# First iteration's setup: FFN weight quantisation in three parts, query and key halves apart, low half of W1 on VectorE

## The edit

The quantisation of the FFN weights is cut into three parts at other places of the list: part 0 (block maximum and scale) behind `norm 0`, part 1 (reciprocal, scaling, exponent mask) behind the first `ctx_split`, part 2 (rounding and scaling back) behind `v0`. It no longer waits for the low half of the query and key weights. Query and key weights are staged in two tiles with semaphores of their own; the query weights lie in `s1` instead of `ot`, and GpSimd forms their low half only behind the first quantised activations. The low half of W1 is formed by VectorE behind `turn 2` instead of by GpSimd in `w1_split`.

```diff
@@ -65,20 +65,21 @@
     def v1(*halves):
         return [("A", "v1", divmod(i, 2)) for i in halves]
 
-    def setup(*names):
-        return [("S", name, ()) for name in names]
+    def setup(name, *args):
+        return [("S", name, args)]
 
     last = EXPERTS * FC + 1 - TAIL
-    s = a("norm", 0) + setup("m_split") + tail(last, TAIL) + a("turn", 0)
-    s += b("out", 0) + a("q0") + [("C", "last_y", ())] + a("ctx_split") + b("out", 1) + setup("qkv_split") + a("s0") + a("v0")
-    s += v1(0, 1, 2) + b("norm3") + a("pt0") + v1(3) + a("k1", 0) + setup("quant_w") + a("pv0") + v1(4, 5)
+    s = a("norm", 0) + setup("m_split") + setup("quant_w", 0) + tail(last, TAIL) + a("turn", 0)
+    s += b("out", 0) + a("q0") + [("C", "last_y", ())] + a("ctx_split") + b("out", 1)
+    s += setup("quant_w", 1) + setup("qkv_split") + a("s0") + a("v0") + setup("quant_w", 2)
+    s += v1(0, 1, 2) + b("norm3") + a("pt0") + v1(3) + a("k1", 0) + a("pv0") + v1(4, 5)
     s += b("turn3") + v1(6, 7) + a("k1", 1) + a("k1", 2) + a("k1", 3) + b("logits")
     s += a("norm", 1) + a("quant1") + b("route") + experts(FILL[0])
-    s += setup("ffn_weights", "consts") + a("turn", 1) + experts(FILL[1])
+    s += setup("ffn_weights") + setup("consts") + a("turn", 1) + experts(FILL[1])
     s += a("gate_up", 0) + a("ffn", 0) + experts(FILL[2]) + a("gate_up", 1) + experts(FILL[3])
     s += a("ffn", 1) + a("hqt", 0) + a("hqt", 1) + experts(FILL[4]) + a("down", 0) + a("down", 1) + experts(FILL[5])
     s += a("hqt", 2) + a("hqt", 3) + experts(FILL[6]) + a("down", 2) + a("down", 3) + setup("w1_split")
-    s += a("norm", 2) + experts(FILL[7]) + a("turn", 2) + experts(FILL[8])
+    s += a("norm", 2) + experts(FILL[7]) + a("turn", 2) + setup("w1_low") + experts(FILL[8])
     s += a("q1", 0) + a("q1", 1) + a("s1", 0) + a("soft_in", 0) + a("exp1", 0) + a("q1", 2) + experts(FILL[9])
     s += a("s1", 1) + a("soft_in", 1) + a("soft_out", 0) + experts(FILL[10]) + a("exp1", 1)
     for hp in range(PAIRS):
...
...
@@ -324,7 +325,7 @@
 
             return v.unsqueeze(1).to_broadcast([P, k, v.shape[1]])
 
-        stage_qk, stage_v = ot_flat[:, 0:2 * INNER], v1[:, TILES - 1, :]
+        stage_k, stage_q, stage_v = ot_flat[:, 0:INNER], flat(s1[:, :, :])[:, 0:INNER], v1[:, TILES - 1, :]
         stage_w1 = setup_area[:, :]
         QW = 3 * IPAD
         wq_raw, wq_tmp1, wq_tmp2 = (setup_area[:, i * QW:(i + 1) * QW] for i in range(3))
@@ -357,8 +358,8 @@
             sp.dma_start(mask1_u[:, :], mask1_g[0].partition_broadcast(P)).then_inc(mask1_loaded.semaphore, 16)
             sp.dma_start(wv0[:, :], wv0_t).then_inc(wv0_loaded.semaphore, 16)
             sp.dma_start(stage_v, wkv1_t[:, INNER:2 * INNER]).then_inc(v_loaded.semaphore, 16)
-            sp.dma_start(stage_qk[:, INNER:2 * INNER], wkv1_t[:, 0:INNER]).then_inc(qk_loaded.semaphore, 16)
-            sp.dma_start(stage_qk[:, 0:INNER], wq1_t).then_inc(qk_loaded.semaphore, 16)
+            sp.dma_start(stage_k, wkv1_t[:, 0:INNER]).then_inc(k_loaded.semaphore, 16)
+            sp.dma_start(stage_q, wq1_t).then_inc(q_loaded.semaphore, 16)
             for dst, src in consts:
                 sp.dma_start(dst, src).then_inc(const_loaded.semaphore, 16)
             sp.wait_ge(gu_done.semaphore, 1)
@@ -410,16 +411,17 @@
 
             def qkv_split(g):
                 pool.wait_ge(qkv_hi_done.semaphore, 2)
-                pool.tensor_tensor(w_qkv_lo[:, 0:2 * INNER], stage_qk,
-                                   w_qkv_hi[:, 0:2 * INNER].bitcast(F32), ALU.subtract).then_inc(qk_lo_done.semaphore, 1)
+                pool.tensor_tensor(w_qkv_lo[:, INNER:2 * INNER], stage_k, w_qkv_hi[:, INNER:2 * INNER].bitcast(F32),
+                                   ALU.subtract).then_inc(k_lo_done.semaphore, 1)
+
+            def ffn_weights(g):
+                pool.wait_ge(qkv_hi_done.semaphore, 3)
+                pool.wait_ge(xq_done.semaphore, xq_done.at(g, 1))
+                pool.tensor_tensor(w_qkv_lo[:, 0:INNER], stage_q, w_qkv_hi[:, 0:INNER].bitcast(F32),
+                                   ALU.subtract).then_inc(q_lo_done.semaphore, 1)
 
             def consts_wait(g):
                 pool.wait_ge(const_loaded.semaphore, const_loaded.at(0, len(consts)))
-
-            def w1_split(g):
-                pool.wait_ge(w1_hi_done.semaphore, 1)
-                pool.tensor_tensor(w1_lo[:, :], stage_w1, w1_hi[:, :].bitcast(F32), ALU.subtract)\
-                    .then_inc(w1_lo_done.semaphore, 1)
 
             def down(g, t):
                 if t == TILES - 1:
@@ -464,7 +466,7 @@
             def area_free(g):
                 pool.wait_ge(w1_lo_done.semaphore, 1)
 
-            run({"qkv_split": qkv_split, "consts": consts_wait, "w1_split": w1_split, "down": down, "ctx_split": ctx_split,
+            run({"qkv_split": qkv_split, "ffn_weights": ffn_weights, "consts": consts_wait, "down": down, "ctx_split": ctx_split,
                  "turn3": turn3, "expert": expert, "last_y": last_y, "area_free": area_free}, pool)
 
         @block.scalar
@@ -488,8 +490,10 @@
                 act.wait_ge(v_loaded.semaphore, v_loaded.at(0, 1))
                 keep(w_qkv_hi[:, 2 * INNER:3 * INNER], stage_v)\
                     .then_inc(qkv_hi_done.semaphore, 1)
-                act.wait_ge(qk_loaded.semaphore, qk_loaded.at(0, 2))
-                keep(w_qkv_hi[:, 0:2 * INNER], stage_qk).then_inc(qkv_hi_done.semaphore, 1)
+                act.wait_ge(k_loaded.semaphore, k_loaded.at(0, 1))
+                keep(w_qkv_hi[:, INNER:2 * INNER], stage_k).then_inc(qkv_hi_done.semaphore, 1)
+                act.wait_ge(q_loaded.semaphore, q_loaded.at(0, 1))
+                keep(w_qkv_hi[:, 0:INNER], stage_q).then_inc(qkv_hi_done.semaphore, 1)
 
             def consts_wait(g):
                 act.wait_ge(const_loaded.semaphore, const_loaded.at(0, len(consts)))
@@ -581,7 +585,7 @@
 
                 return dve.tensor_tensor(dst, src, hi.bitcast(F32), ALU.subtract)
 
-            def quantise(step, g, first, v, t1, t2):
+            def quantise(step, g, first, v, t1, t2, part=None):
 
 
                 def done(i, instruction):
@@ -589,17 +593,17 @@
                     dve.wait_ge(step.semaphore, step.at(g, first + i))
 
                 sc, rs = scale[:, 0:v.shape[1]], rscale[:, 0:v.shape[1]]
-                done(1, dve.tensor_reduce(sc, v, AX, ALU.max, apply_absolute_value=True))
-                done(2, dve.tensor_scalar(sc, sc, 1.0 / 6.0, 1e-12, ALU.mult, ALU.max))
-                done(3, dve.reciprocal(rs, sc))
-
-                done(4, dve.scalar_tensor_tensor(t1, v, 1.0 - 2.0 ** -22, wide(rs, BLOCK), ALU.mult, ALU.mult))
-
-
-                done(5, dve.tensor_scalar(t2.bitcast(I32), t1.bitcast(I32), 0x7F800000, None, ALU.bitwise_and))
-                done(6, dve.tensor_scalar(t2, t2, 1.0, 1.5 * 2.0 ** 22, ALU.max, ALU.mult))
-                done(7, dve.tensor_tensor(t1, t1, t2, ALU.add))
-                done(8, dve.tensor_tensor(t1, t1, t2, ALU.subtract))
+                if part in (None, 0):
+                    done(1, dve.tensor_reduce(sc, v, AX, ALU.max, apply_absolute_value=True))
+                    done(2, dve.tensor_scalar(sc, sc, 1.0 / 6.0, 1e-12, ALU.mult, ALU.max))
+                if part in (None, 1):
+                    done(3, dve.reciprocal(rs, sc))
+                    done(4, dve.scalar_tensor_tensor(t1, v, 1.0 - 2.0 ** -22, wide(rs, BLOCK), ALU.mult, ALU.mult))
+                    done(5, dve.tensor_scalar(t2.bitcast(I32), t1.bitcast(I32), 0x7F800000, None, ALU.bitwise_and))
+                if part in (None, 2):
+                    done(6, dve.tensor_scalar(t2, t2, 1.0, 1.5 * 2.0 ** 22, ALU.max, ALU.mult))
+                    done(7, dve.tensor_tensor(t1, t1, t2, ALU.add))
+                    done(8, dve.tensor_tensor(t1, t1, t2, ALU.subtract))
                 return lambda out_v, b: dve.tensor_tensor(out_v, t1[:, b, :], wide(sc[:, b], BLOCK), ALU.mult)
 
             def blocks(v):
@@ -609,12 +613,12 @@
                 dve.wait_ge(m_hi_done.semaphore, 1)
                 low(m_lo[:, :], ybank[:, 1, 0:D], m_hi[:, :]).then_inc(m_done.semaphore, 1)
 
-            def quant_w(g):
-
-                dve.wait_ge(qk_lo_done.semaphore, 1)
-                dve.wait_ge(wffn_loaded.semaphore, wffn_loaded.at(0, 5))
-                scaled = quantise(wq_step, 0, 0, blocks(wq_raw), blocks(wq_tmp1), blocks(wq_tmp2))
-                scaled(blocks(wq_raw), slice(0, QW // BLOCK)).then_inc(wq_step.semaphore, 1)
+            def quant_w(g, part):
+                if part == 0:
+                    dve.wait_ge(wffn_loaded.semaphore, wffn_loaded.at(0, 5))
+                scaled = quantise(wq_step, 0, 0, blocks(wq_raw), blocks(wq_tmp1), blocks(wq_tmp2), part)
+                if part == 2:
+                    scaled(blocks(wq_raw), slice(0, QW // BLOCK)).then_inc(wq_step.semaphore, 1)
 
             def ffn_weights(g):
                 dve.wait_ge(wq_kept.semaphore, 1)
@@ -639,6 +643,10 @@
 
```

(19 more changed lines are left out.)

## The computation

```python
x = x + _L0_xattn_ref(_layernorm(x), ctx_1024, ctx_1024, mask_BxSxS2_ff0, Wq, Wk, Wv)      # one head of 128
x = x + _L0_ffn_ref(_layernorm(x), w_gate, w_up, w_down)                                   # silu(gate) * up, fp4 blocks of 16
x = x + _L1_xattn_ref(_layernorm(x), ctx_1024, mask_BxS2_bf1, Wq, Wkv, Wout, b_out)        # 16 heads of 64
x = x + _L1_ffn_ref(_layernorm(x), Wr, br, W1, b1, W2, b2)                                 # 8 experts of 512, entmax gates
...
def fp4_quant_dequant(x):      # of activations and of w_gate, w_up, w_down
    xb = x.reshape(shape[:-1] + (shape[-1] // BLOCK, BLOCK))
    scale = jnp.maximum(jnp.max(jnp.abs(xb), axis=-1, keepdims=True) / 6.0, 1e-12)
    q = _GRID[jnp.searchsorted(_MID, jnp.abs(xb / scale))] * jnp.sign(xb / scale) * scale
```

## Baseline

| | before |
|---|---|
| time, median of 3 runs (lowest to highest) | 1990.82 us (1990.78 to 1991.31) |
| profiled execution: its own time, its span | 1988.87 us, 1987.1 us |
| mean granted TensorE clock, share of full speed | 0.985 |
| busy share of the span: PE, DVE, ACT, POOL | 92%, 71%, 52%, 19% |
| PE busy tenths, slices 1 to 4 of 40 (49.7 us each) | 5, 4, 8, 9 |
| PE busy in 0 to 130 us of the span | 75.0 us |
| PE busy in 70 to 80 us of the span | 0.0 us |

### Profiler output for the unedited kernel

One profiled execution on the slowest core, in us unless ns is written; L12 is line 12 of the kernel. 1 busy time (PEld: TensorE's weight loads), 2 busy tenths in 40 slices (PEclk: granted clock), 3 DMA queues, 4 the chain that ended last, 5 costly groups with the idle time before them and its releaser, 6 DMA issues. The chain is left out here.

```text
span 1987.1 us, 40598 instructions
## 1 busy us (share of the span) xinstructions
PE 1834.8 (92%) x16315; PEld 1607.1 (81%) x16315; DVE 1419.9 (71%) x4046; ACT 1027.5 (52%) x1832; POOL 377.2 (19%) x326
## 2 busy tenths in 40 slices
PE   5489999999999999999999999999999999999988
PEld 4378888888888888888888888888888888878878
DVE  6777777767877777777777777777777777777651
ACT  3264645545564464645546464564645546464543
POOL 2202121131112212121131211212021131211213
PEclk8699999999999999999999999999999999999989
DMA  4000000000000000000000000000000000000000
GB/s 159 25 13 4 2 21 2 21 1 7 15 2 21 1 21 1 2 21 1 21 1 7 16 2 21 1 21 1 2 21 2 21 1 7 16 2 6 1 7 6
DMA packets 33322, 25.97 MB, mean 13 GB/s; under 512 B 10416, under 2 KB 30192, under 8 KB 32880
## 3 DMA queue, kind: packets, MB, share of 16 engines
q1 hardware_dynamic: 33136, 23.38, 3.8%
HBM read 19.18 MB, written 4.19 MB: 12 GB/s over the span
## 5 line engine op out<-in xcount | busy, mean ns | idle before, releaser
L1096 PEld LDWEIGHTS ybank<-w2s,ht 128*128 128x128 f32 x4096 | 534.1, 191 | 54.2 <-issue 8.9
L563 ACT ACTIVATE ht<-hbank,b1s 128x512 f32<-128x512 f32 x512 | 351.7, 687 | 412.9 <-PE hbank L883 408.4
L1096 PE MATMUL ybank<-w2s,ht 128*128 128x128 f32 x4096 | 540.6, 275 | 2.5 <-ACT ht L563 2.5
L449 POOL TENSOR_TENSOR setup_area<-setup_area,gates 128x512 f32<-128x512 f32 x128 | 135.9, 1062 | 1293.3 <-DVE setup_area L858 1293.3
L881 PE MATMUL hbank<-x_hi,w_hi 128*128 128x512 f32 x512 | 241.6, 472 | 0.0
L882 PE MATMUL hbank<-x_lo,w_hi 128*128 128x512 f32 x512 | 203.5, 398 | 0.0
L883 PE MATMUL hbank<-x_hi,w_lo 128*128 128x512 f32 x512 | 202.8, 396 | 0.0
L473 ACT ACTIVATE p1t<-bank 64x512 f32<-64x512 f32 x256 | 151.6, 592 | 78.5 <-PE bank L1042 77.1
L453 POOL TENSOR_TENSOR setup_area<-setup_area 128x512 f32<-128x512 f32 x128 | 163.1, 1274 | 10.0
L776 DVE TENSOR_TENSOR s<-bank,mask_s 128x512 f32<-128x512 f32 x128 | 88.4, 691 | 97.2 <-PE bank L1033 97.2
L1054 PE MATMUL bank<-p1t,v 128*64 128x128 f32 x2048 | 141.4, 280 | 13.4 <-ACT p1t L473 13.4
(11 more groups left out here) (188 smaller groups left out, 3314.6 us busy)
## 6 DMA issues: line engine op xcount, KB each, us to landing
x_in<-in_x SPq DMA_DIRECT2D x16, 256.0 KB, 2.9
ct<-in_ctx_t SPq DMA_DIRECT2D x16, 256.0 KB, 3.2
out<-setup_area SPq DMA_DIRECT2D x16, 256.0 KB, 2.3
mask_s<-in_mask SPq DMA_DIRECT2D x32, 64.0 KB, 2.8
w2s<-in_w SPq DMA_DIRECT2D x1, 2048.0 KB, 10.7
setup_area<-in_w SPq DMA_DIRECT2D x1, 2048.0 KB, 8.6
mask_u<-in_mask SPq DMA_DIRECT2D x16, 64.0 KB, 3.1
v<-in_wkv_t SPq DMA_DIRECT2D x1, 512.0 KB, 4.5
```

The source lines that it names most:

```text
L449: pool.tensor_tensor(y, y, wide(gates[:, :, e], D), ALU.mult).then_inc(y_weighed.semaphore, 1)
L563: act.activation(ht[:, n % HT_SLOTS, :], hbank[:, n % 2, :], ACT.Relu, bias=b1s[:, n:n + 1])\
L1096: mm = pe.matmul(ybank[:, e % 2, tok(t)], ht[:, (n - 1) % HT_SLOTS, tok(t)], w2s[:, n - 1, :], start=(f == 0 and t == 0), stop=(f == FC - ...
```

## A guess before measuring

The prediction took TensorE to bound the kernel overall, but VectorE's chain to bound the first pass. Savings of 7.5 + 8.6 less costs of 0.5 and 0.5 gave 15.1 us, from 1990.8 to 1975.7 us, range 1972.5 to 1979.5 us.

## Timing with the edit

Change in run time: -0.71%.

| | before | after |
|---|---|---|
| time, median (lowest to highest) | 1990.8 us (1988.72 to 1991.31) | 1975.88 us (1972.85 to 1976.85) |
| ratio of the two, 95% interval | | 0.9929 (0.9917 to 0.9941) |
| profiled execution: its own time, its span | 1988.87, 1987.1 us | 1976.85, 1975.1 us |
| mean granted TensorE clock | 0.985 | 0.984 |
| PE busy in 0 to 130 us of the span | 75.0 us | 86.6 us |

The first fence is the timeline of VectorE (DVE) around the first attention, after the change; it answers to the earlier trace rows. Columns as there: start, duration, instruction, idle time ahead and what ended it.

What follows compares the result with a forecast made beforehand.

Steps and rivals of the forecast that it cites:

- The larger part: Third layer norm: a 128x4 VectorE subtraction, held 8.77 us beside GpSimd's 8.80 us, would take about 0.2 us; 8.6 us go.
- The smaller part: First attention: weight quantisation no longer stands between the product (24.37 us) and its reader (32.08 us); saves 7.5 us.
- The first two parts: Weight quantisation on VectorE: pieces of 1.4 and 2.7 us would find holes of 1.95 and 3.50 us.
- The third part: Weight quantisation behind the first softmax: 5.4 us on VectorE, starting in idle 3.61 us, ending about when the attention product does.
- W1 on VectorE: Ahead of the first softmax: subtraction estimated at 4.8 us in a hole of 4.33 us; about 0.5 us stays visible.
- The query half on GpSimd: Ahead of the gate product: 2.2 us of GpSimd work beside small VectorE work, taken to cost 0.5 us.
- What is saved early reaches the end: Later passes: they keep TensorE full and have no fixed time to meet, so the first pass's saving should reach the end.
- The prediction's way to a slower kernel: Quantisation saves nothing and delays a transpose 1.6 us, W1 takes 8.8 us in view, query half 2.2 us: 1994.8 us; chance 0.02.

## Review

### Why the prediction was right

The forecast was 1975.7 us (1972.5 to 1979.5), measured were 1975.88 us. The main cause, in two parts, is that VectorE's chain in the first pass lost two stretches, 7.4 and 8.6 us, during which TensorE had nothing else to do: it had stood idle for 6.79 us until the first attention's output was there and for 14.18 us until the third layer norm was done, and the second of these waits is now 5.57 us. Both parts came out by the mechanism that the prediction gave. That the total lies within 0.2 us of the forecast is in part luck: two small terms missed by 0.5 and 0.8 us, in opposite directions, and the difference of the medians is only known to within 2.4 us.

**The larger part: GpSimd's subtraction for W1 had held VectorE for 8.6 us.** Before, a VectorE subtraction of 128x4 in the third layer norm took 8.77 us while GpSimd subtracted 128x4096 for 8.80 us. The prediction said that it would take about 0.2 us and that 8.6 us would go. It takes 0.15 us, and the lead of the changed kernel grew from 5.94 us at the start of that norm to 14.55 us at its last step, by 8.61 us. With that subtraction alone moved to VectorE the kernel took 1981.9 us, 8.9 us less than before; with it alone put back on GpSimd the changed kernel took 1983.8 us and the 8.77 us instruction was back. With GpSimd doing the same work in one instruction of 8.89 us, only begun 4.2 us later behind the norm, it took 1975.3 us. So not GpSimd's work as such cost 8.6 us, but its place beside instructions that read two tensors of SBUF. The Trainium skill, "SBUF — State Buffer", section "Who interferes with whom", says that such a VectorE instruction contends with a GpSimd instruction that reads SBUF, that whichever issues first blocks the other fully, and that on trn2 a `tensor_reduce` never does. This case's traces agree: under GpSimd's 8.89 us the reduction kept its 0.69 us, a read of PSUM as well, and the first instruction with two SBUF inputs was stretched from 0.69 to 1.15 us, to just behind GpSimd's end.

**The smaller part: the weight quantisation left the space between the attention product and its reader.** The prediction said 7.5 us, because the product ended at 24.37 us and its reader started at 32.08 us behind nine instructions of quantisation. Measured: the reader starts at 24.72 us, 7.36 us earlier. The first two parts were said to fit into VectorE's holes of 1.95 and 3.50 us, and they did: the instructions behind them start no later (11.42 against 11.51 us, 16.02 against 16.03 us). The third part was sized at 5.4 us and was to end about when the product does; it took 5.8 us (18.71 to 24.51 us) and ended 0.4 us behind the product (24.14 us). Its first instruction, a `tensor_scalar` on 1152 columns, took 1.61 instead of 0.76 us beside GpSimd's subtraction of the key weights (16.93 to 19.71 us): the hold that the prediction removed at the norm came in here, for 0.85 us, and it had no term for it. With the three parts together behind the first attention's softmax, without the dropped wait, the reader started at 28.33 us and the kernel took 1979.1 us. Against 32.08 and 24.72 us, about half of this gain, 3.75 us, is thus the dropped wait for GpSimd's low half of the query and key weights, and 3.61 us are the earlier places of two parts.

**W1 on VectorE: said 0.5 us in view, measured none.** The prediction put the moved subtraction at 4.8 us, from 1.35 us for 1152 columns, in a hole of 4.33 us; the instruction took 4.42 us and ended at 75.06 us, where the first softmax began. TensorE's score product, which that softmax reads, ended at 74.94 us, so that nothing was lost. The lead ahead of it and behind it is 14.55 and 14.56 us.

**The query half on GpSimd: said 0.5 us, measured 0.6 us.** Behind the quantised activations GpSimd now subtracts 128x1024 for 2.37 us, and a VectorE instruction of 128x8 on the router's bias (`br_half`) beside it takes 1.76 instead of 0.16 us. The next VectorE instruction, the low half of the transposed activations (`xt_lo`), starts at 38.45 us. Its high half, `xt_hi`, started at 37.16 us, and before the change `xt_lo` started 0.72 us behind that, which would be 37.88 us here: the hold costs 0.57 us. The timeline of the changed kernel, GpSimd and VectorE:

```profile
36.02 2.37 POOL L420 TENSOR_TENSOR w_qkv_lo<-s,w_qkv_hi 128x1024 fp32r<-128x1024 f32 x1 [16.31 <-DVE xn L607]
...
35.80 0.95 DVE L586 TENSOR_TENSOR gu_lo<-hbank,gu_hi 128x352 fp32r<-128x352 f32 x2
36.66 1.76 DVE L637 TENSOR_SCALAR br_half<-br_s 128x8 f32<-128x8 f32 x1
38.45 0.69 DVE L586 TENSOR_TENSOR xt_lo<-bank,xt_hi 128x512 fp32r<-128x512 f32 x1
```

`gu_lo`, which reads `hbank` in PSUM, runs beside GpSimd at its usual pace (0.95 us for two, as before); `br_half`, a single-source instruction in SBUF, ends at 38.42 us, right behind GpSimd's 38.39 us. The Trainium skill, "SBUF — State Buffer", section "Who interferes with whom", lists `tensor_scalar` among the instructions that can enter a mode with both ports and then contend; the 1.76 us fit it.

**A term that the prediction did not have: 0.8 us of TensorE's clock.** It comes in at two places. The first is the transposes of the quantised activations, four matmuls on TensorE, before (first) and after:

```profile
43.33 0.63 PE L917 MATMUL bank<-ident,xn 128*128 128x128 f32 x4 [4.16 <-issue]
```

```profile
35.98 1.09 PE L927 MATMUL bank<-ident,xn 128*128 128x128 f32 x4 [5.97 <-issue]
```

The granted clock was 1.00 before (42 to 44 us) and 0.50 after (36 to 38 us), the higher and the lower of its two levels. TensorE had stood idle for 4.16 us ahead of them before and for 5.97 us after; with the quantisation in one piece it was 3.50 us and they took 1.09 us all the same. What made the clock fall is not settled. `xt_hi`, which reads their product, has a lead of 6.90 us where it was 7.35 us: 0.45 us are gone, and with the 0.57 us above the lead at `xt_lo` is 6.33 us. The second place lies between there and the third norm, where the lead falls to 5.94 us. The twelve matmuls of the down projection take 2.93 us after and 2.63 us before, the six transposes ahead of them 1.54 and 1.45 us. The granted clock of the stretch around them is 0.50 after (58 to 63 us) and 0.66 before (64 to 69 us), where it rose within the step. In both kernels TensorE had stood idle for about 3 us just ahead of that stretch.

**What is saved early reaches the end.** The prediction said that the later passes keep TensorE full and have no fixed time to meet. The lead is 14.56 us at the first softmax of the second attention, 14.54 us at the store of the first group and 14.31 us at 1191 us. The interval between the stores of two groups is about 118.8 us in both. From 240 to 1190 us TensorE is busy for 95% of the time in both. In the two profiled executions only 12.0 us are left at the end: one interval of the changed kernel is 120.34 us long, which costs 1.6 us, and 0.75 us go behind the 14th store. The stretches of both kernels in the middle of that long interval, with busy time by engine (PE, PEld, DVE, ACT, POOL), granted TensorE clock, DMA share and GB/s:

```profile
1250.00:1290.00 40.00, 38.27 (x396) 33.65 (x397) 28.98 (x69) 19.95 (x34) 8.24 (x7) 1.00 0.01 2
```

```profile
1250.00:1290.00 40.00, 38.35 (x469) 31.98 (x468) 29.46 (x63) 24.58 (x42) 4.65 (x4) 0.96 0.00 1
```

Before (first) the clock is at 1.00, after (second) at 0.96: it fell for a short time between 1265 and 1275 us. The four timed executions of the changed kernel spread over 4 us, and their median is 14.9 us below that of before; the ledger by instructions gives 14.56 us. The other variants bear this out on the median: with W1 on GpSimd behind the norm, the quantisation in one piece, W1 alone moved, and W1 put back, the leads at that softmax are 14.42, 10.64, 7.97 and 5.50 us and the medians lie 15.5, 11.7, 8.9 and 7.0 us below the kernel before. In their single traces, though, the lead at the first store is 10.91, 12.16, 7.07 and 4.62 us, so that 14.56 and 14.54 us agree so well in the changed kernel is partly chance.

The sum as predicted was 7.5 + 8.6 - 0.5 - 0.5 = 15.1 us; by the traces it is 7.36 + 8.61 - 0.0 - 0.57 - 0.45 - 0.39 = 14.56 us, where the last two are the clock's. The prediction's way to a slower kernel, in which the W1 subtraction would take 8.8 us in view on VectorE and the split of the quantisation would save nothing, did not occur: the instruction takes 4.42 us there and none of it is seen.

### What to carry to other kernels

Look for a small VectorE instruction that takes as long as a GpSimd instruction beside it: the profile shows the hold as busy time of VectorE, not as a wait, and it lasts until GpSimd's instruction ends, however few elements VectorE has (8.77 us for 128x4, 1.76 us for 128x8). Either give the work to VectorE in a hole (here 4.42 us in one of 4.33 us, nothing seen), or let GpSimd start it where VectorE reads PSUM, reduces or waits (here 8.89 us of GpSimd work held VectorE for 0.46 us). Where a long sequence on an in-order engine stands between a product and its reader, cut it at places where that engine already waits, look at what the other engine does beside each piece (one of the moved instructions took 1.61 instead of 0.76 us), and ask first whether it waits for something that it does not need.

### What the runs showed of the hardware

- GpSimd is held as well, when VectorE was first. Its subtraction of 128x1024 took 2.37 us behind the quantised activations but 2.78 us earlier in the pass, where VectorE's subtraction with two SBUF inputs ran on into it for half a microsecond (GpSimd from 16.93 us, VectorE until 17.48 us). With the quantisation in one piece it took 2.80 us at the same place.

```profile
16.93 2.78 POOL L414 TENSOR_TENSOR w_qkv_lo<-ot,w_qkv_hi 128x1024 fp32r<-128x1024 f32 x1 [0.54 <-ACT w_qkv_hi L475]
```

- The same float32 subtraction of 128x4096 in SBUF takes 4.42 us on VectorE and 8.8 us on GpSimd, 1.08 and 2.15 ns for one column.
- The granted TensorE clock of the first 120 us differs between profiled executions of kernels that do the same work there, and so do the times of TensorE's steps: the score product of 32 matmuls ahead of the first softmax took 1.30 us where the clock rose within it and 1.97 us where it stayed at 0.50. In 80 to 90 us the clock was 0.83 in the changed kernel and 0.66 in the one with W1 on GpSimd behind the norm, in 110 to 120 us 0.92 and 0.57. The first store of the latter came 3.6 us later (244.24 against 240.61 us), although its first softmax was only 0.1 us later and its second 0.6 us; and yet the medians of the two are 0.6 us apart. Whether the clock made all of the 3.6 us is not shown. The gain of a step is better read at the instruction behind it than at the end of a single trace.
